# A graph network's gated node stage: gates turned back at the end of a group, stores moved to SyncE, and a layer norm taken per edge instead of per node

### What does this kernel compute?

```python
def _layernorm(x, axis=-1, eps=1e-05): ...        # (x - mean) / sqrt(var + eps)
# layer 2 (gated), h = relu(layernorm(x))
agg = segment_sum(relu(concat(h[src], h[dst], edge_attr_4) @ W_msg1 + b_msg1) @ W_msg2 + b_msg2, dst)
z = sigmoid(concat(h, agg) @ W_z + b_z)
r = sigmoid(concat(h, agg) @ W_r + b_r)
cand = tanh(concat(r * h, agg) @ W_h + b_h)
x = x + (1 - z) * h + z * cand                     # x2 in the kernel
# layer 3
h2 = relu(layernorm(x))
x_ = layernorm(h2) * ln1_g + ln1_b
m = leaky_relu(concat(x_[dst], x_[src], edge_attr_64) @ conv_w1 + conv_b1) @ conv_w2 + conv_b2
x = h2 + segment_sum(m, dst)                       # then a feed-forward part
```

### What does the change do?

In the gated stage TensorE turns back group g-2 behind the gates of group g, no longer ahead of them. VectorE takes the sum and its statistics one group later (g-3 instead of g-2), by two paired statistics instructions over 256 elements (which leave each row's mean and sum of squares) in place of four plus four aggregations. The second norm's statistics, variance, power and offset leave the stage, and the rows shrink from 132 to 130 values. ScalarE makes the next group's rows first and rectifies one group later, last. SyncE issues the stores, six groups behind its loads. In the second message stage the norm of h2 is now taken for each end of each edge: four paired statistics, a square root, a reciprocal and an offset per group, between the eight rectified tiles and the eight scaled ones.

```diff
-X2 = D + 4
+X2 = D + 2
...
+STORE_LAG = 6
...
+def pair_stats(nc, stats, rows, count=T):
...
+    for i in range(count // 2):
         last = nc.vector.bn_stats(stats[:, i, :], rows[:, 2 * i:2 * i + 2, :].rearrange("p t d -> p d t"))
     return last
...
+        stats = sc.sb("stats", [P, 2, T, 6])
+        std = sc.sb("std", [P, 2, 2 * T])
+        inv = sc.sb("inv", [P, 2, 2 * T])
+        off = sc.sb("off", [P, 2, 2 * T])
+        stats_ready, std_ready = sc.sem("stats_ready"), sc.sem("std_ready")
...
+            def scales(s, j):
+
+                if two:
+                    return inv[:, s, j:j + 1], off[:, s, j:j + 1]
...
+                return rows[:, D:D + 1], rows[:, D + 1:D + 2]
...
+            def moments(g, s):
+                dve.wait_ge(h_ready, g + 1)
+                if past(g, 2):
+                    dve.wait_ge(std_ready, g - 1)
+                pair_stats(nc, stats[:, s, :, :], h[:, s, :, :], 2 * T).then_inc(stats_ready, 1)
+                if past(g, 2):
+                    dve.wait_ge(u_ready, g - 1)
+                dve.wait_ge(std_ready, g + 1)
+                nc.vector.reciprocal(inv[:, s, :], std[:, s, :]).then_inc(inv_ready, 1)
+                dve.wait_ge(inv_ready, g + 1)
+                nc.vector.scalar_tensor_tensor(off[:, s, :], by_row(stats[:, s, :, :])[:, :, 1], -1.0, inv[:, s, :],
+                                               ALU.mult, ALU.mult).then_inc(off_ready, 1)
...
+                if two:
+                    moments(g, s)
+                    dve.wait_ge(off_ready, g + 1)
                 for j in range(2 * T):
-                    if two:
-                        dve.wait_ge(h_ready, 2 * T * g + j + 1)
                     rows = h[:, s, j, :] if two else x_src[:, s, j, 0:D] if j < T else x_dst[:, s, j - T, 0:D]
-                    scale, offset = scales(s, j, D + 2 if two else D)
+                    scale, offset = scales(s, j)
                     last = nc.vector.tensor_scalar(u[:, s, j, :], rows, scale, offset, ALU.mult, ALU.add)
                 last.then_inc(u_ready, 1)
...
                     for j in range(2 * T):
                         rows = x_src[:, s, j, :] if j < T else x_dst[:, s, j - T, :]
-                        nc.scalar.activation(h[:, s, j, :], rows[:, 0:D], ACT.Relu, scale=rows[:, D:D + 1],
-                                             bias=rows[:, D + 1:D + 2]).then_inc(h_ready, 1)
+                        last = nc.scalar.activation(h[:, s, j, :], rows[:, 0:D], ACT.Relu, scale=rows[:, D:D + 1],
+                                                    bias=rows[:, D + 1:D + 2])
+                    last.then_inc(h_ready, 1)
+                    act.wait_ge(stats_ready, g + 1)
+                    if past(g, 2):
+                        act.wait_ge(inv_ready, g - 1)
+                    nc.scalar.activation(std[:, s, :], by_row(stats[:, s, :, :])[:, :, 2], ACT.Sqrt, scale=1.0 / D,
+                                         bias=c["ln_eps"][:, :]).then_inc(std_ready, 1)
...
-    stats = sc.sb("stats", [P, 2, T, 6])
-    mom = sc.sb("mom", [P, 2, T, 2])
+    stats = sc.sb("stats", [P, 2, T // 2, 6])
     var = sc.sb("var", [P, 2, T])
-    var_b = sc.sb("var_b", [P, 2, T])
-    stats_b = sc.sb("stats_b", [P, 2, T, 6])
-    mom_b = sc.sb("mom_b", [P, 2, T, 2])
...
+            def store(g, s):
+                sp.wait_ge(off_ready, g + 1)
+                sp.dma_start(block_of(x2_v, g), x2[:, s, :, :].rearrange("p t d -> p (t d)")).then_inc(x2_out[s], 16)
+                sp.wait_ge(h2_ready, g + 1)
+                sp.dma_start(block_of(y_v, g), h2[:, s, :, :].rearrange("p t d -> p (t d)")).then_inc(h2_out[s], 16)
...
+                if past(g, STORE_LAG):
+                    store(g - STORE_LAG, (s - STORE_LAG) % RING)
...
         @block.gpsimd
...
                 nc.gpsimd.tensor_tensor(gated[:, s % 2, :], z[:, s % 2, :], step_t[:, s % 2, :],
                                         ALU.mult).then_inc(gated_ready, 1)
 
-            def scale(g, s):
+            def scale(g, k, s):
                 pool.wait_ge(var_ready, g + 1)
+                if past(g, RING):
+                    pool.wait_ge(x2_out[s], 16 * k)
                 nc.gpsimd.tensor_tensor(x2[:, s, :, D], var[:, s % 2, :], c["power"][:, 0:T],
...
-            def scale_b(g, s):
-                pool.wait_ge(var_b_ready, g + 1)
...
             def step(g, k, s):
                 blend(g, s)
                 if past(g, 1):
-                    scale(g - 1, (s - 1) % RING)
-                if past(g, 2):
-                    scale_b(g - 2, (s - 2) % RING)
-                if past(g, 3):
-                    store(g - 3, (s - 3) % RING)
+                    scale(g - 1, *before(k, s, 1))
...
         @block.vector
...
-            def back(g, k, s):
+            def blend(g, s):
                 dve.wait_ge(gated_ready, g + 1)
                 if past(g, 2):
                     dve.wait_ge(back_made, g - 1)
-                nc.vector.tensor_tensor(o_t[:, s % 2, :], gated[:, s % 2, :], h_t[:, s % 2, :], ALU.add).then_inc(o_t_ready, 1)
+                nc.vector.tensor_tensor(o_t[:, s % 2, :], gated[:, s % 2, :], h_t[:, s % 2, :],
+                                        ALU.add).then_inc(o_t_ready, 1)
...
             def finish(g, k, s):
                 dve.wait_ge(back_made, g + 1)
...
                 nc.vector.tensor_tensor(x2[:, s, :, 0:D], p_o[:, :, :], x[:, s, :, 0:D], ALU.add).then_inc(sum_ready, 1)
                 dve.wait_ge(sum_ready, g + 1)
-                for j in range(T):
-                    last = nc.vector.bn_stats(stats[:, s % 2, j, :], x2[:, s, j, 0:D])
-                last.then_inc(stats_ready, 1)
+                pair_stats(nc, stats[:, s % 2, :, :], x2[:, s, :, 0:D]).then_inc(stats_ready, 1)
...
-                dve.sem_inc(sc.ticks, 1)
-                for j in range(T):
-                    last = nc.vector.bn_aggr(mom[:, s % 2, j, :], stats[:, s % 2, j, :])
-                last.then_inc(mom_ready, 1)
-                dve.wait_ge(mom_ready, g + 1)
                 if past(g, 2):
                     dve.wait_ge(inv_ready, g - 1)
-                nc.vector.tensor_scalar(var[:, s % 2, :], mom[:, s % 2, :, 1], LN_EPS, None,
-                                        ALU.add).then_inc(var_ready, 1)
+                nc.vector.tensor_scalar(var[:, s % 2, :], by_row(stats[:, s % 2, :, :])[:, :, 2], 1.0 / D, LN_EPS,
+                                        ALU.mult, ALU.add).then_inc(var_ready, 1)
 
             def offset(g, s):
                 dve.wait_ge(inv_ready, g + 1)
-                nc.vector.scalar_tensor_tensor(x2[:, s, :, D + 1], mom[:, s % 2, :, 0], -1.0, x2[:, s, :, D], ALU.mult,
...
-            def again(g, s):
-                dve.wait_ge(h2_ready, g + 1)
...
+                nc.vector.scalar_tensor_tensor(x2[:, s, :, D + 1], by_row(stats[:, s % 2, :, :])[:, :, 1], -1.0,
+                                               x2[:, s, :, D], ALU.mult, ALU.mult).then_inc(off_ready, 1)
 
             def step(g, k, s):
                 dve.wait_ge(flipped, g + 1)
                 if past(g, 2):
                     dve.wait_ge(o_t_ready, g - 1)
                 nc.vector.tensor_scalar_max(h_t[:, s % 2, :], p_h[:, :], 0.0).then_inc(h_t_ready, 1)
+                if past(g, 4):
+                    offset(g - 4, (s - 4) % RING)
                 if past(g, 3):
-                    offset(g - 3, (s - 3) % RING)
-                if past(g, 4):
-                    offset_b(g - 4, (s - 4) % RING)
-                if past(g, 2):
-                    finish(g - 2, *before(k, s, 2))
-                if past(g, 3):
-                    again(g - 3, (s - 3) % RING)
+                    finish(g - 3, *before(k, s, 3))
                 dve.wait_ge(r_ready, g + 1)
                 dve.wait_ge(h_t_ready, g + 1)
                 if past(g, 2):
                     dve.wait_ge(c_made, g - 1)
                 nc.vector.tensor_tensor(rh[:, s % 2, :], r[:, s % 2, :], h_t[:, s % 2, :], ALU.mult).then_inc(rh_ready, 1)
                 if past(g, 1):
-                    back(g - 1, *before(k, s, 1))
+                    blend(g - 1, (s - 1) % RING)
...
         @block.scalar
...
                 nc.scalar.activation(a_t[:, s % 2, :], p_a[:, :], ACT.Copy).then_inc(a_t_ready, 1)
-                if past(g, 3):
-                    rectify(g - 3, *before(k, s, 3))
-                if past(g, 1):
-                    candidate(g - 1, (s - 1) % RING)
                 if ahead(g, groups):
                     rows(g + 1, *after(k, s))
+                if past(g, 1):
+                    candidate(g - 1, (s - 1) % RING)
+                if past(g, 4):
+                    rectify(g - 4, *before(k, s, 4))
                 act.wait_ge(r_made, g + 1)
...
         @block.tensor
...
                 last.then_inc(flipped, 1)
-                if past(g, 2):
-                    turn_back(g - 2, (s - 2) % RING)
                 if past(g, 1):
```

(72 more changed lines are left out.)

### What does the profiler show before the change?

The page is one execution under the profiler, slowest core; times in us unless marked ns, Lnnn a source line. Parts: engine busy times, 40 slices in busy tenths (PEclk is TensorE's granted clock), DMA queues, the critical chain, the costliest instruction groups (busy, mean ns, idle before and its releaser), DMA issues. The chain is left out here.

```text
span 5475.4 us, 68540 instructions
## 1 busy us (share of the span) xinstructions
PE 2975.7 (54%) x13524; PEld 2004.0 (37%) x13524; DVE 2763.1 (50%) x11327; ACT 2618.0 (48%) x6522; POOL 3734.3 (68%) x3336
## 2 busy tenths in 40 slices
PE   1222121000544545699996888888699993222266
PEld 1112121000333333344443444444466662222255
DVE  3443443997333333488886333333499992100056
ACT  3555554896111111477775433333377771111178
POOL 4777776787777777588887777777423226777712
PEclk8555555555766766899998999999899996555579
DMA  7434344664333333344443444444333333333388
GB/s 266 90 84 90 85 89 78 208 223 157 61 58 61 59 60 59 85 145 147 147 147 116 96 97 93 97 93 96 80 132 131 130 116 65 60 62 59 51 262 306
DMA packets 391420, 621.75 MB, mean 114 GB/s; under 512 B 91064, under 2 KB 194684, under 8 KB 389696
## 3 DMA queue, kind: packets, MB, share of 16 engines
q0 software_dynamic: 196000, 273.43, 23.7%
q1 hardware_dynamic: 188040, 313.91, 18.2%
q10 hardware_dynamic: 7320, 33.78, 1.6%
HBM read 361.02 MB, written 259.84 MB: 113 GB/s over the span
## 5 line engine op out<-in xcount | busy, mean ns | idle before, releaser
L262 POOL DMA_INDIRECT agg<-msg_out,msg_target x392 | 630.9, 1609 | 160.9 <-issue 113.3
L238 PE MATMUL att_sums<-att_val,att_same 128*128 128x130 f32 x784 | 185.0, 429 | 749.9 <-ACT att_val L432 396.5
L238 PE MATMUL msg_p_sum<-msg_msg,msg_same 128*128 128x128 f32 x1568 | 285.8, 356 | 458.9 <-DVE msg_msg L758 458.8
L282 POOL DMA_INDIRECT msg_x_src<-x,msg_idx x392 | 394.9, 1007 | 152.1 <-issue 117.9
L282 POOL DMA_INDIRECT msg_x_dst<-x,msg_idx x392 | 383.9, 979 | 119.5 <-issue 119.5
L238 PEld LDWEIGHTS msg_p_sum<-msg_msg,msg_same 128*128 128x128 f32 x1568 | 262.8, 262 | 538.0 <-DVE msg_msg L758 278.4
L238 PEld LDWEIGHTS att_sums<-att_val,att_same 128*128 128x128 f32 x784 | 172.2, 332 | 762.4 <-issue 762.4
L238 PE MATMUL conv_sums<-conv_val,conv_same 128*128 128x128 f32 x784 | 181.7, 425 | 467.0 <-ACT conv_val L1484 233.0
L881 PE MATMUL msg_p_src<-ident,msg_u 128*128 128x128 f32 x392 | 119.2, 330 | 489.5 <-DVE msg_u L780 489.5
L262 POOL DMA_INDIRECT agg<-conv_out,conv_target x196 | 314.5, 1605 | 89.2 <-issue 66.6
L262 POOL DMA_INDIRECT agg<-att_out,att_target x196 | 316.2, 1613 | 77.1 <-issue 58.3
(11 more groups left out here) (181 smaller groups left out, 10420.6 us busy)
## 6 DMA issues: line engine op xcount, KB each, us to landing
agg<-zero SPq DMA_DIRECT2D x98, 512.0 KB, 4.4
x<-gru_x POOLq DMA_DIRECT2D x98, 264.0 KB, 2.4
ff_x<-x SPq DMA_DIRECT2D x98, 264.0 KB, 2.8
x<-ff_x POOLq DMA_DIRECT2D x98, 262.0 KB, 2.5
nconv_x<-x SPq DMA_DIRECT2D x98, 262.0 KB, 4.9
natt_agg<-agg SPq DMA_DIRECT2D x98, 260.0 KB, 2.8
x<-natt_x POOLq DMA_DIRECT2D x98, 260.0 KB, 2.8
gru_x<-x SPq DMA_DIRECT2D x98, 260.0 KB, 3.4
```

The source lines that it names most:

```text
L238: product = nc.tensor.matmul(sums[:, j, 0:columns], K.same[:, s, i, (j - first) * P:(j - first + 1) * P], rows[:, s, i, :], start=(i == fi ...
L262: pool.indirect_dma_start(table[:, :], bass.IndirectOffsetOnAxis(ap=K.target[:, s, j:j + 1], axis=0), out[:, s, j, :], None, compute_op=AL ...
L282: pool.indirect_dma_start(rows[:, s, j, :], None, source[:, :], bass.IndirectOffsetOnAxis(ap=K.idx[:, s, at + j:at + j + 1], axis=0)).then ...
```

### How long did it take before?

| | |
|---|---|
| time, median of 3 runs | 5467.95 us (5465.2 to 5472.89) |
| the profiled execution | 5477.05 us |
| its span in the profile | 5475.4 us |
| PE / DVE / ACT / POOL busy, whole span | 54% / 50% / 48% / 68% |
| gated stage, 2300 to 2900 us: PE / DVE / ACT / POOL busy | 92% / 88% / 78% / 83%, TensorE clock granted 1.00 |
| gated stage: PE instructions in these 600 us | 1998, at 24 per group: 7.21 us per group |
| second message stage, 3200 to 3600 us: PE / DVE / ACT / POOL busy | 84% / 36% / 37% / 80%, clock 0.97 to 0.98 |
| second message stage: from one group's gathers to the next one's | 3305.75 to 3323.71 us: 18.0 us |

### What was predicted before the run?

It took a new ring through GpSimd (7.1 us a group) to bound the gated stage and GpSimd-issued gathers (18 us) the message stage: 5468 - 11 + 5 = 5462 us, 8 times in 10 between 5412 and 5494.

### Faster or slower?

Run time went up by 0.68%.

The changed kernel takes **5503.15 us** (median of 4 runs, 5499.8 to 5506.75) against 5466.57 us for the kernel before in the same job. The ratio is 1.0068, 95% interval 1.0052 to 1.0084: slower by 0.7%, outside the range that was given. The profiled execution has a span of 5498.1 us (before 5475.4).

A forecast was written before the change was run, and what follows sets the result against it.

The forecast's parts named there:

- the gated stage gives back 11 us: Gated stage: 7.1 us a group, only 0.1 under the old period, so 98 x 0.11, about 11 us, saved.
- The steady period of 18 us hides the per-edge norm: Second message stage: u comes some 5 us later per group, hidden because gathers need only tiles of two groups before.
- the drain: End of the second message stage: the per-edge norm's delay shows there once, about 5 us, an estimate.
- The ring in the gated stage: Gated stage: new loop through GpSimd, variance, power, blend, then VectorE's addition ahead of the next h_t; 7.1 us once round.
- the blend: Gated stage, within the 7.1 us: GpSimd's step 1.34 and gated 1.35 us, which VectorE adds at the step's end.
- the 70 us that TensorE's idle time promised: Gated stage: saving promised by TensorE's idle time; were the ring no limit, the kernel would take about 5405 us.
- The rival that was named: Gated stage: power stretched to 1.29 us, hand-overs add 0.1, ring 7.45 us, time near 5495 us; slower overall given 0.27.

The follow-up runs named there:

- the adds moved: Changed kernel with GpSimd issuing two adds, six gathers, two adds, two gathers per group in the second message stage, instead of two, four, two, four: 5516.72 us, ratio 1.0084.

### Why was the prediction wrong?

The forecast was 5468 - 11 + 5 = 5462 us: the gated stage gives back 11 us, and the message stage costs 5 us, once, at its end. Measured were 5503.15 us. The main cause of the slowdown is the second message stage: 926.4 us from its first to its last group instead of 859.5, because one DMA-issuing instruction of GpSimd in nearly every group is held for 1.6 to 1.9 us while VectorE runs the leak (three instructions for the leaky rectifier). With the message part of the change alone (the norm per edge, behind the old gated stage) the kernel took 5536.76 us, 67.3 more than the kernel before; with the gated part alone (no norm of h2 in the message stage) 5435.74, 33.7 less.

- **"The steady period of 18 us hides the per-edge norm": this step failed.** The dependences were read rightly: gathers never wait for the later tiles. But GpSimd sets this stage's pace (0.3 us between one issue and the next, before and after), and it can be slowed without a semaphore. The norm delayed VectorE's leak by 3.8 us within the group, to the moment at which GpSimd begins to issue a scatter-add; that issue took 3.2 to 3.5 us instead of 1.62, and the period went from 17.9 to 19.3 us. The amount of VectorE's work does not set the period: with two more statistics ahead of the leak, which moved it by 0.7 us, the period was 18.3 us and the time 5464.61 us, and with the leak taken off VectorE 18.1 us and 5455.38 us. The hold itself is older than the change: in the kernel before the leak held 25 gathers by 0.4 to 0.55 us each; why it lasts longer now stays open. Only the drain had been charged to this stage, 5 us; that term measured 5.2 (61.2 against 56.0).
- **The ring in the gated stage: right.** The forecast had VectorE's h_t, sum, statistics and variance, GpSimd's power and blend, and VectorE's o_t follow each other once per group. It was put at 7.1 us (its terms add up to 7.13) and one turn reads 7.12; the mean period is 7.27, since other turns are longer. The old period was 7.24 by the same measure (702.6 us over 97 periods), so the stage gave back nothing where 11 us were forecast. The term that was too small is the blend: GpSimd's two products (step and gated) and VectorE's r x h overlap and are all longer (1.45 and 1.47 us in the mean for the products instead of 1.26 and 1.27, 1.73 us in the median instead of 0.69 for r x h). With the power one group later, out of the ring, the period was 6.47 us and the kernel took 5430.86 us: the 70 us that TensorE's idle time promised were real, and the ring withheld them.
- **What the forecast left out on the other side.** The stretch from the last h_t to the message stage shrank from 53.4 to 35.7 us (53.7 with the message part alone, 35.9 with the gated part alone; that the second norm's end is what left it is argued, not tested). The feed-forward stage, which reads rows of 130 values instead of 132, is 10 us faster: GpSimd's sum over them takes 1.19 instead of 1.28 us. Both together are worth 27 us and still do not pay for the message stage.
- **The rival that was named** (5495 us, by a stretched power) came near the time by luck, by another road: the power itself ran in 1.01 us.

The Trainium skill, "SBUF — State Buffer", section "Who interferes with whom", says that VectorE and GpSimd share a pair of SBUF ports under an exclusive lock, and that a VectorE instruction with two inputs in SBUF contends for it with a GpSimd instruction that reads SBUF. By that rule r x h would wait for GpSimd's product and then hold the next one; the trace agrees (r x h starts 0.07 us behind the product of 1.27 us and takes 1.74, and the next product takes 1.60).

### What carries over to other kernels?

Where GpSimd's issuing of DMAs sets the period, slack on the other engines is not free to be filled: look in the trace at what VectorE runs at the start of each issue, and ask where a change moves it. Here the leak and sometimes the key comparisons held an issue, scaled tiles and statistics did not. Shifting the leak by 0.7 us was worth 39 us here, with more work done. Whenever an engine's step is moved a group later, go once round every dependence that closes within one group; a small instruction placed ahead of a long one in program order (a power of four values) can put the whole chain into the period.

### What did the runs show of the hardware?

In the changed kernel an issue by GpSimd that began between 0.08 us ahead of VectorE's leak and 0.18 us into it was held through all three of the leak's instructions, which run back to back with both inputs in SBUF. A scatter-add then ended 1.49 to 1.51 us behind the end of the third, its usual 1.62 us less 0.13; a gather, with the adds moved, mostly 0.82 us behind it, its usual 0.95 less 0.13. With two statistics ahead of the leak, adds that began 1.0 to 1.25 us into it were held by 0.5 to 0.8 us, again to its end.

Not every instruction of VectorE does this. In the changed kernel no issue that was 0.13 us old while VectorE ran the eight scaled tiles (126 issues) or the statistics (48) took over 0.1 us more than usual. The key comparisons, with the leak off VectorE, held the add through their whole run in about half of the groups, nearly always one that began 0.06 to 0.08 us ahead of them; adds that began 0.01 to 0.04 us ahead were let through.

The leak itself did not always do it either. In the kernel before, a gather that began 0.11 us ahead of it took its usual 0.99 us, and gathers that began within it were let through at the next change from one of its instructions to the following one, or held to its end late in the run, 0.55 us at most. There each of the three had its input from ScalarE only 0.03 to 0.18 us before it began; in the changed kernel all three inputs were ready at least 0.86 us before the leak. Whether that is why the run stays closed to GpSimd was not tested. The issue takes its row numbers from a tile in SBUF; whether that read is what waits was not tested either.

The Trainium skill, "SBUF — State Buffer", section "Who interferes with whom", infers that a tensor_tensor on VectorE takes only the read side of the shared port pair, while descriptor generation needs the write side, so that such an instruction would not stall a DMA that GpSimd issues. Here the leak's scalar_tensor_tensor, with both inputs in SBUF, did hold GpSimd's indirect DMAs, by 1.84 us, so the inference does not carry over to these.
